# Attention scores and head maxima on two 64-row tiles of TensorE, two heads each

## The edit

The array is used as two tiles of 64 rows. Each holds two heads of the group (64 partitions of K), and its queries are laid out over two heads only (200 columns in place of 400). Each score product becomes two, at rows 0 and 64, that write different banks; a bank holds two key tiles of one row tile, so the six steps of VectorE's subtraction per group are now "pair of key tiles, row tile", still 400 columns each. The maxima go to four banks (`pm` and `psc`) in two rounds of two heads, in place of four rounds of one head in one pair of banks. The products of both rounds wait for all subtractions of the current group, since `psc` is shared. The shares of the projections and the order of some small steps are set anew; GpSimd's lay-out of the queries halves.

```diff
 NQ = GH * LQ
+NR = 2
+RK = P // NR
+RH = GH // NR
+RQ = RH * LQ
+ORDER = (0, 2, 1, 3)
 UK = DC
...
-SHARES = ((3, 4, 1, 4, 4), (2, 3, 0, 3, 4), (3, 3, 3, 3, 4), (2, 3, 2, 2, 3))
+SHARES = ((2, 3, 2, 5, 4), (2, 2, 0, 4, 4), (2, 3, 5, 2, 4), (2, 2, 4, 2, 2))
...
         mx = sb("mx", [LQ, GH])
-        junk = sb("junk", [LQ, 2, HALF], BF16)
-
-        qbh = [sb(f"qbh{i}", [P, GH, LQ], F32R) for i in range(2)]
-        qbl = [sb(f"qbl{i}", [P, GH, LQ], F32R) for i in range(2)]
+        junk = [sb(f"junk{i}", [LQ, 2, HALF], BF16) for i in range(NR)]
+
+        qbh = [sb(f"qbh{i}", [P, RH, LQ], F32R) for i in range(2)]
+        qbl = [sb(f"qbl{i}", [P, RH, LQ], F32R) for i in range(2)]
         qth, qtl = sb("qth", [P, NG, LQ], F32R), sb("qtl", [P, NG, LQ], F32R)
...
         pa = [ctx.enter_context(nc.psum_tensor(f"pa{i}", [P, 512], F32)) for i in range(2)]
-        psc = [ctx.enter_context(nc.psum_tensor(f"psc{i}", [P, 512], F32)) for i in range(2)]
+        psc = ctx.enter_context(nc.psum_tensor("psc", [P, 2, 512], F32))
         pm = ctx.enter_context(nc.psum_tensor("pm", [P, 2, 512], F32))
...
-        def s_bank(t):
-
-            return pm[0:KT, t - 2, 0:NQ] if t in (2, 3) else psc[t % 2][0:KT, 0:NQ]
+        def s_bank(pair, r):
+
+            return (psc, pm, psc)[pair][0:KT, r, 0:2 * RQ]
+
+        def m_banks(h):
+
+            return (pm, psc)[h // RH]
...
-            def max_head(G, kpar, c, h, nxt=None):
-
-                if h == 0:
+            def max_heads(G, kpar, c, j, nxt=None):
+
+                if j == 0:
                     wait(pe, qb_hi, G + 1)
...
-                    wait(pe, s_used, NT * (G - 1) + 4)
-
-                wait(pe, max_used, GH * G + h)
+                    wait(pe, s_used, NT * G)
+
+                wait(pe, max_used, GH * G + NR * j)
                 for i in range(2):
-                    last = pe.matmul(pm[0:LQ, i, 0:HALF], qbh[c % 2][:, h, :], kh[kpar][:, c, i * HALF:(i + 1) * HALF],
-                                     start=True, stop=True)
-                last.then_inc(max_ready, 1)
+                    for r in range(NR):
+                        at = slice(r * RK, (r + 1) * RK)
+                        last = pe.matmul(m_banks(r * RH + j)[0:LQ, i, 0:HALF], qbh[c % 2][at, j, :],
+                                         kh[kpar][at, c, i * HALF:(i + 1) * HALF], start=True, stop=True,
+                                         tile_position=(r * RK, 0))
+                        if i == 1:
+                            last.then_inc(max_ready, 1)
...
-            def scores(G, g, par, tiles):
-
-                if 0 in tiles:
+            def scores(G, g, par, pairs):
+
+                if 0 in pairs:
                     wait(pe, qb_ready, G + 1)
-                q_h = qbh[g % 2][:, :, :].rearrange("p h q -> p (h q)")
-                q_l = qbl[g % 2][:, :, :].rearrange("p h q -> p (h q)")
-                for t in tiles:
-                    if t in (0, 1):
-
-                        wait(pe, s_used, NT * G + t - 1)
-                    elif t in (2, 3):
-
+                for pair in pairs:
+                    if pair == 2:
+                        wait(pe, s_used, NT * G + NR)
+                    else:
                         wait(pe, max_used, GH * (G + 1))
-                    else:
-                        wait(pe, s_used, NT * G + t - 3)
-                    k_h, k_l = kh[par][:, g, t * KT:(t + 1) * KT], kl[par][:, g, t * KT:(t + 1) * KT]
-                    o = s_bank(t)
-                    pe.matmul(o, k_h, q_h, start=True, stop=False)
-                    pe.matmul(o, k_h, q_l, start=False, stop=False)
-                    pe.matmul(o, k_l, q_h, start=False, stop=True).then_inc(s_ready, 1)
+                    for u in range(2):
+                        t = 2 * pair + u
+                        for k, (kk, qq) in enumerate(((kh, qbh), (kh, qbl), (kl, qbh))):
+                            for r in range(NR):
+                                at = slice(r * RK, (r + 1) * RK)
+                                last = pe.matmul(s_bank(pair, r)[:, u * RQ:(u + 1) * RQ],
+                                                 kk[par][at, g, t * KT:(t + 1) * KT],
+                                                 qq[g % 2][at, :, :].rearrange("p h q -> p (h q)"),
+                                                 start=(k == 0), stop=(k == 2), tile_position=(r * RK, 0))
+                                if u == 1 and k == 2:
+                                    last.then_inc(s_ready, 1)
...
-                    def next_max(h):
+                    def next_max(j):
                         if g < NG - 1:
-                            max_head(G + 1, par, g + 1, h)
+                            max_heads(G + 1, par, g + 1, j)
                         elif more:
-                            max_head(G + 1, 1 - par, 0, h, nxt=b + 1)
+                            max_heads(G + 1, 1 - par, 0, j, nxt=b + 1)
...
-                    scores(G, g, par, (0, 1, 2, 3))
+                    scores(G, g, par, (0, 1))
                     if g or prev:
...
                     project(0)
-                    scores(G, g, par, (4, 5))
+                    scores(G, g, par, (2,))
                     if g == 0 and more:
...
                         positions(b, kind, b - 1)
+                    project(1)
                     next_max(0)
-                    project(1)
-                    next_max(1)
                     if g == 0:
...
                     project(2)
-                    next_max(2)
+                    next_max(1)
                     if g == 1 and prev:
...
                     project(3)
-                    next_max(3)
                     weigh_values(b, G, par, g)
...
                 for t in tiles:
-                    act.wait_ge(s_used, NT * G + t + 1)
+                    act.wait_ge(s_used, NT * G + NR * (t // 2) + NR)
                     alone(act, A["passed"])
...
                 act.wait_ge(max_used, GH * G + h + 1)
-                act.activation(diag[:, h, :], ident[0:LQ, 0:LQ], ACT.Copy, scale=mx[:, h:h + 1]).then_inc(diag_ready, 1)
+                at = ORDER[h]
+                act.activation(diag[:, at, :], ident[0:LQ, 0:LQ], ACT.Copy, scale=mx[:, at:at + 1]).then_inc(diag_ready, 1)
...
                         diagonal(G + 1, 0)
+                        diagonal(G + 1, 1)
+                    if g == 1 and more:
+                        q_copy(b, kind)
                     if more and even:
                         unit(b + 1, g // 2, 1, 1 - par)
-                    if g == 1 and more:
-                        q_copy(b, kind)
-                    if follow:
-                        diagonal(G + 1, 1)
                     if more:
...
-            def shifted(G, tiles):
-
-                if 0 in tiles:
+            def shifted(G, pairs):
+
+                if 0 in pairs:
                     dve.wait_ge(shift_ready, G + 1)
...
                     wait(dve, sum_step, N_SUM * G - 1)
-                for t in tiles:
-                    dve.wait_ge(s_ready, NT * G + t + 1)
-                    dve.tensor_tensor(prob[0:KT, t, :], s_bank(t), shift[:, :],
-                                      ALU.subtract).then_inc(s_used, 1)
+                for pair in pairs:
+                    for r in range(NR):
+                        dve.wait_ge(s_ready, NT * G + NR * pair + r + 1)
+                        dve.tensor_tensor(prob[0:KT, 2 * pair:2 * pair + 2, r * RQ:(r + 1) * RQ],
+                                          s_bank(pair, r).rearrange("p (u n) -> p u n", u=2),
+                                          shift[:, r * RQ:(r + 1) * RQ].unsqueeze(1).broadcast_to([KT, 2, RQ]),
+                                          ALU.subtract).then_inc(s_used, 1)
...
                 alone(dve, A["passed"])
-                dve.tensor_tensor_reduce(junk[:, :, :], pm[0:LQ, :, 0:HALF], mrow[mpar][:, :, :], 1.0, MASKED,
-                                         ALU.add, ALU.max, mx[:, h:h + 1]).then_inc(max_used, 1)
+                at = ORDER[h]
+                dve.tensor_tensor_reduce(junk[h % NR][:, :, :], m_banks(at)[0:LQ, :, 0:HALF], mrow[mpar][:, :, :], 1.0, MASKED,
+                                         ALU.add, ALU.max, mx[:, at:at + 1]).then_inc(max_used, 1)
...
-                    shifted(G, (0, 1, 2, 3))
-                    shifted(G, (4, 5))
+                    shifted(G, (0, 1))
+                    shifted(G, (2,))
                     if g == 0 and more:
                         x_lo(b, kind, b + 1)
-                    next_max(0)
-                    if keys:
-                        key_lo(b + 1, g // 2, 0, 1 - par)
                     if g or prev:
...
                         chosen = choices(b, kind, b - 1)
+                    next_max(0)
+                    next_max(1)
+                    if keys:
+                        key_lo(b + 1, g // 2, 0, 1 - par)
                     if g == 3 and prev:
                         slots_of(chosen, b - 1)
```

(32 more changed lines are left out.)

## What the kernel has to compute

```python
x = x + tanh(g_xattn[0]) * attention(layernorm(x), ctx, ctx, mask, ...)   # 16 heads, DK = 32
    scores = einsum('bhqd,bhkd->bhqk', Q, K) / sqrt(32); softmax; weighted sum of V; @ W_o.T + b_o
x = x + tanh(g_ffn[0]) * experts(layernorm(x), W1, b1, W2, b2, Wr, br)     # 8 experts, top 2 of a router
```

## The kernel as it stood

| | |
|---|---|
| profiled execution, its own time | 2065.9 us |
| its span | 2064.3 us |
| PE, matmul busy | 1819.4 us (88%) |
| PE weight loads busy | 1546.5 us (75%) |
| VectorE (DVE) busy | 1031.8 us (50%) |
| ScalarE (ACT) busy | 862.9 us (42%) |
| GpSimd (POOL) busy | 1103.8 us (53%) |
| chain that ended last | PE 74%, DVE 16%, issue 5%, ACT 3% |
| stretch 300 to 1300 us (attention): PE, DVE, ACT, POOL busy | 885.03, 601.54, 438.93, 511.69 us |
| stretch 1345 to 2064 us (experts): PE busy | 665.96 us |
| mean granted clock of TensorE, whole span | 0.963 |

### Its profile

The page is one execution under the profiler, slowest core; times in us unless marked ns, Lnnn a source line. Parts: engine busy times, 40 slices in busy tenths (PEclk is TensorE's granted clock), DMA queues, the critical chain, the costliest instruction groups (busy, mean ns, idle before and its releaser), DMA issues.

```text
span 2064.3 us, 35326 instructions
## 1 busy us (share of the span) xinstructions
PE 1819.4 (88%) x12354; PEld 1546.5 (75%) x12355; DVE 1031.8 (50%) x2157; ACT 862.9 (42%) x1485; POOL 1103.8 (53%) x787
## 2 busy tenths in 40 slices
PE   6899889889888988989889887299999999999990
PEld 5777777777777777777777775188998989888890
DVE  3455565565565665665665665423332333333424
ACT  3344444444444444434434434134443444444520
POOL 2344544544544544545545535356655576675873
PEclk9999999999999999999999998699999999999995
DMA  5211221221231221221221203335534455453545
GB/s 188 73 57 35 71 87 33 70 90 33 64 96 33 64 90 39 64 88 41 64 88 41 64 13 107 120 120 171 172 136 157 144 177 172 144 201 132 189 131 178
DMA packets 103413, 208.22 MB, mean 101 GB/s; under 512 B 11344, under 2 KB 62224, under 8 KB 102652
## 3 DMA queue, kind: packets, MB, share of 16 engines
q1 hardware_dynamic: 90364, 173.96, 26.1%
q0 software_dynamic: 10880, 28.34, 4.4%
q10 hardware_dynamic: 2048, 4.33, 0.6%
HBM read 149.03 MB, written 57.54 MB: 100 GB/s over the span
## 4 chain that ended last, share of the span: by engine, by line
PE 74%; DVE 16%; issue 5%; ACT 3%; DMA 1%; POOL 1%; DVEq 0%; POOLq 0%; ACTq 0%
PE ph L1347 16%; PE py L1360 5%; PE py L1359 5%; PE py L1361 5%; PE pa L363 4%; PE po L476 4%; PE pa L364 4%; PE pa L365 4%; DVE junk L812 4%; PE pt L496 3%; PE pm L436 3%; PE pa L355 3%; PE pt L413 2%; PE pa L356 2%; PE pa L357 2%
## 5 line engine op out<-in xcount | busy, mean ns | idle before, releaser
L1509 POOL TENSOR_TENSOR wl<-wraw,wh 128x1024 fp32r<-128x1024 f32 x172 | 409.1, 2398 | 172.6 <-ACT wh L1389 168.1
L812 DVE CUSTOM_DVE_ANT_0 junk<-pm,mrow 100x732 bf16<-100x732 f32 x256 | 235.0, 918 | 139.1 <-PE pm L436 131.7
L1444 DVE CAST hh<-ph 128x384 fp32r<-128x384 f32 x176 | 98.2, 558 | 407.6 <-ACT ph L1404 407.6
L1060 POOL TENSOR_TENSOR acc<-prob 122x800 f32<-122x800 f32 x64 | 121.9, 1905 | 288.2 <-ACT prob L670 288.2
L670 ACT ACTIVATE prob<-prob,mkey 122x400 f32<-122x400 f32 x384 | 220.0, 623 | 126.5 <-DVE prob L797 126.1
L797 DVE TENSOR_TENSOR prob<-psc,shift 122x400 f32<-122x400 f32 x256 | 139.3, 571 | 204.3 <-PE psc L466 116.8
L1347 PE MATMUL ph<-xh,wh 128*128 128x384 f32 (+1 forms) x704 | 224.6, 319 | 12.4 <-issue 12.4
L1347 PE MATMUL ph<-xh,wl 128*128 128x384 f32 (+1 forms) x704 | 224.3, 319 | 0.0
L436 PE MATMUL pm<-kh,qbh 128*100 128x366 f32 x512 | 142.7, 361 | 92.1 <-DVE mx L812 88.2
L1404 ACT ACTIVATE ph<-ph,b 128x384 f32<-128x384 f32 x176 | 97.6, 554 | 301.9 <-PE ph L1347 301.7
L1347 PE MATMUL ph<-xl,wh 128*128 128x384 f32 (+1 forms) x704 | 223.7, 318 | 0.0
(11 more groups left out here) (180 smaller groups left out, 4052.6 us busy)
## 6 DMA issues: line engine op xcount, KB each, us to landing
wraw<-in_W SPq DMA_DIRECT2D x176, 512.0 KB, 4.5
expert_slots<-zero SPq DMA_DIRECT2D x32, 1024.0 KB, 9.7
craw<-in_ctx SPq DMA_DIRECT2D x16, 732.0 KB, 5.5
craw<-in_ctx SPq DMA_DIRECT2D x16, 712.0 KB, 5.4
xr<-expert_slots SPq DMA_DIRECT2D x10, 768.0 KB
expert_slots<-y POOLq DMA_DIRECT2D x7, 768.0 KB, 4.0
xn<-in_x SPq DMA_DIRECT2D x16, 200.0 KB
x<-in_x SPq DMA_DIRECT2D x16, 200.0 KB
```

Source lines behind the costliest of these rows:

```text
L812: dve.tensor_tensor_reduce(junk[:, :, :], pm[0:LQ, :, 0:HALF], mrow[mpar][:, :, :], 1.0, MASKED, ALU.add, ALU.max, mx[:, h:h + 1]).then_in ...
L1509: pool.tensor_tensor(wl[j % RING][:, :, :], wraw[(j // 2) % RAW][:, :, j % 2, :], f32(wh[j % RING][:, :, :]), ALU.subtract).then_inc(e_lo, 1)
```

## On the chip

Faster: a run takes 7.1% less time than it did.

The changed kernel took 1921.78 us (median of 4 runs, 1920.14 to 1925.53), the kernel before, beside it, 2067.97 us: a ratio of 0.9294, 95% interval 0.9275 to 0.9314, 146 us less.

What follows compares the result with a forecast made beforehand. TensorE's order of work was taken to bound the attention phase, 19.6 us per group. Savings of 1.1 + 0.6 + 0.7 less 1.0 added us gave 1.4 us per group, 90 us over 64 groups: 1980 us, range 1925 to 2050.

Steps and rivals of the forecast that it cites:

- the size of the wait: TensorE's wait for VectorE's maxima before refilling pm: 1.9 us per group, counted at 1.2 after two rounds, 0.7 saved.
- Scores in tiles: Attention score products: 18 per group as side-by-side pairs, 0.12 us each in place of 0.18, 1.1 us per group saved.
- Maxima in tiles: Attention products for the maxima: 8 per group at 0.16 us each become 4 pairs, 0.6 us per group saved.
- Added costs: Attention, per group: about eight more array changes at 0.1 us, later first subtraction and first round 0.2 us; together 1.0 us.
- The other side: Attention: row tiles do not overlap, wait stays 1.9 us or above; 1 us more per group, 2130 us; slower given 0.14.

## Review

### Why the prediction was off

**The main cause of the 146 us** is that TensorE no longer waits for VectorE's maxima, and that took two parts of the change together. With products of 128 rows throughout and the old shares, two rounds in four banks made the kernel 44 us slower (2110.3 us), VectorE's new order alone 4 us slower (2070.0 us), and both together 107 us faster (1959.2 us); the new shares added 15 us (1943.8 us). TensorE's wait for a maximum was 116.7 us before, 127.2 us with the order alone, 81.9 us in fewer and longer pauses with the rounds alone, 16.1 us with rounds and order, and 4.9 us with rounds, order and shares. The clock has a share too. Four us times what the granted clock lacked to 1.00, added up over 60 to 1100 us, makes 17 us before, 57 us with the rounds alone and 2 us with rounds, order and shares: by this estimate some 15 of the 122 us of the last are the clock's, and the 40 us that the rounds alone lose there are most of why they made the kernel slower. The reason for the waits is in the traces: with one pair of banks every reduction needs a new answer from TensorE, so the order has nothing to put side by side; with four banks a round waits for two reductions, and if VectorE does its small steps between them, TensorE stands for up to 5.2 us. Where both maxima of a round follow one another at once, the projections cover the round. "Rounds" here takes in ScalarE's new order of small steps and a second buffer for the reductions' by-product, which no run takes apart from them.

**The step that failed was the size of the wait.** The prediction took 1.9 us per group as TensorE's wait for maxima and counted it at 1.2 us after the change, 0.7 us or 45 us in all saved. It fell to 5.7/64 = 0.1 us, and rounds, order and shares without any tile were worth 122 us, 1.9 us per group. The prediction saw two maxima in a row ahead of the second round and priced them as a wait of 1.2 us; it read neither VectorE's new order, in which the slots, 3.2 us of small steps between the first and the second maximum in the timeline of the kernel before, go behind the second, nor that projections lie between the rounds. It also divided by 51 groups in 1000 us, counted from GpSimd's waits, and there were 54 (18.5 us each), which makes the wait before 1.8 us per group.

**Scores in tiles:** 1.1 us per group was counted as saved, from a step of 0.12 us in place of 0.18. The step was better, 0.107 us, and it was right that the tiles overlap. On the timeline, measured from the start of the product ahead of a block to the start of what follows it, the two blocks of a group shrank from 2.45 + 1.10 us to 1.73 + 0.92 us, edges included, 0.9 us or 58 us in all; measured were 29 us (1950.4 to 1921.8 us). The rest came back as waits and clock: TensorE's weight loads wait for the freed score banks 12.6 us in place of 0.3, for `ot` (the normalised heads, from VectorE) 32.5 in place of 28.5, and the granted clock over 60 to 1100 us was 0.99 in place of 1.00, which by the product of 0.01 and 1040 us is about 10 us, an estimate. What the tiles are worth depends on the rest of the kernel: in the kernel before, tiled scores alone gained nothing (2074.1 us, 0.4% slower), and there the clock took 55 us in place of 17.

**Maxima in tiles:** 0.6 us per group was counted as saved before the edges. They cost 7 us in all (1943.8 to 1950.4 us): a round took 1.06 us with its neighbours where four full products took 1.01.

**Added costs:** 0.1 us was counted for each of eight changes of the array in a group, 0.8 us. The timelines show more: 0.27 us at the edges of each of two score blocks, and about 0.39 us around each of two rounds of maxima (two pairs and the two projections beside them took 1.06 us, and four steps of 0.167 us would have been 0.67), 1.3 us together. (0.10 us of that is there with full products too, as what follows the first score block is in tiles of 32 columns in both kernels.) By the forecast's own price the four changes around the maxima were 0.4 us against 0.6 saved; they cost 0.8 against 0.7, so the maxima lost. Another 0.2 us was counted for later starts of the first subtraction and the first round. No run takes that apart.

So the forecast had 0.7 us per group for the two rounds, where 122 us or 1.9 came, and 0.7 us for the tiles after all added costs, where 22 us or 0.3 came. One error made the gain too small, the other too large, and the second hid part of the first.

**The other side** that was named, tiles that do not overlap and a wait that stays, did not come. With the rounds but VectorE's old order the kernel took 2110.3 us, near the 2130 us named, but not for the reason given: there the two maxima of a round did not stand in a row, the wait for a maximum was 81.9 us or 1.3 per group and not 1.9, and no product was in tiles.

So tiles, the part that gave the change its name, are worth 29 - 7 = 22 us on top of the rest, and the rounds with order and shares 122 us; together 144 of the 146 us. The split holds for parts taken off in this sequence: with the old shares the tiles are worth 38 us (1959.2 to 1920.9 us). Open is how the gain splits within VectorE's order, as its steps were moved together, how much of the rounds' part is ScalarE's order, and why the shares count 15 us with 128-row products and nothing with tiles. In both cases they cut the loads' waits for maxima and for the low halves of the keys (by 25 and 28 us) and lengthen that for `ot` by 7 us; with tiles the granted clock over 60 to 1100 us fell from 1.00 to 0.99, and with 128-row products it stayed at 1.00.

### What to carry to other kernels

When an engine waits for another's result per item, more banks can cost time as long as the consumer does other work between the items of a round, as here: 44 us lost with the banks alone, 107 us won once the order went with them. Look at what its program puts between them before pricing the round, and price the two changes together. Fewer columns in front of pauses that stay may bring nothing: scores that by the timelines take 58 us less left the kernel 0.4% slower when they were the only change. A split of the array gained here in blocks of six and twelve pairs of 200 columns and lost in blocks of two pairs of 366.

### What the runs showed of the hardware

Some small steps of VectorE that read and write SBUF took many times their length while GpSimd was in a large sum. The step `gone`, 100 x 8 elements, took 231 ns at the least and 1614 ns in the median of 16. In the timeline of the kernel before:

```profile
759.18 1.88 POOL L1061 TENSOR_TENSOR acc<-acc,prob 122x800 f32<-122x800 f32 x1
759.22 0.22 DVE L897 TENSOR_REDUCE idf<-skv 100x8 f32<-100x64 f32 x1
...
759.47 1.62 DVE L899 TENSOR_SCALAR gone<-rankv,cum 100x8 f32<-100x8 f32 x1
```

It ends at 761.09 us, when GpSimd's sum does (761.06), while the step ahead of it, a reduction with one input, passed in 0.22 us under the same sum. The Trainium skill, "SBUF — State Buffer", section "SBUF: two separate sides", describes a pair of ports for which VectorE and GpSimd hold an exclusive lock through a whole instruction; the rows agree with it. The alignment was read, not tested by a run.

In the stretches read, TensorE's granted clock fell after long pauses: with two rounds in four banks, 128-row products and VectorE's old order, TensorE was busy 2.56 and 1.24 us in two stretches of 4 us, and was granted 0.60 in the second of them and 0.54 in the next, in which it was busy throughout. So a pause cost more than its length in that kernel. The kernel with 128-row products and new rounds, order and shares was granted 1.00 over 60 to 1100 us.
